# Attention and a 4-bit feed-forward on one core: ScalarE's table pieces and copy of sums moved behind the step's last exponentials

**Profile.** How to read it: one execution, slowest core, us unless ns; L and a number is a source line. 1 busy time by engine, 2 the same in 40 slices (tenths; PEclk the granted TensorE clock), 3 DMA queues, 4 the chain that set the end, 5 groups by cost and what they waited for, 6 DMA issues and landing times. The chain is left out here.

```text
span 1234.6 us, 17703 instructions
## 1 busy us (share of the span) xinstructions
PE 1153.5 (93%) x6640; PEld 385.6 (31%) x6640; DVE 824.3 (67%) x976; ACT 736.0 (60%) x1384; POOL 246.3 (20%) x195
## 2 busy tenths in 40 slices
PE   4499997899999999999999999888999999999998
PEld 2144431222222222222222222113444444444443
DVE  6465477989999999999999999941421331331231
ACT  2434336988999989999999899895310320320220
POOL 1443241252222202312123122230700000000000
PEclk9899997999999999999999999999999999999999
DMA  7145523233140322313313114014220010020000
GB/s 250 43 120 147 130 76 96 62 92 108 53 139 19 121 62 61 111 47 90 93 45 112 53 53 134 16 44 163 76 77 26 0 68 34 0 68 34 0 0 34
DMA packets 63649, 91.16 MB, mean 74 GB/s; under 512 B 24880, under 2 KB 33360, under 8 KB 63584
## 3 DMA queue, kind: packets, MB, share of 16 engines
q1 hardware_dynamic: 55600, 64.57, 17.1%
q0 software_dynamic: 6176, 25.37, 6.8%
q10 hardware_dynamic: 1808, 0.35, 0.2%
HBM read 64.25 MB, written 25.75 MB: 73 GB/s over the span
## 5 line engine op out<-in xcount | busy, mean ns | idle before, releaser
L118 DVE TENSOR_REDUCE negmax<-psM 128x1 f32<-128x1024 f32 x512 | 602.8, 1219 | 32.8 <-PE psM L109 28.1
L785 ACT ACTIVATE probs<-psE 128x512 f32<-128x512 f32 x1024 | 529.0, 607 | 56.4 <-PE psE L891 56.3
L891 PE MATMUL psE<-qa,ka 50*128 50x512 f16 x1024 | 310.4, 386 | 20.4 <-ACT probs L785 14.2
L109 PE MATMUL psM<-ka,qa 48*128 48x512 f16 x1024 | 299.2, 385 | 21.5 <-DVE negmax L118 18.1
L903 PE MATMUL psV<-probs,va 128*17 128x512 f32 x2048 | 274.4, 603 | 0.0
L891 PEld LDWEIGHTS psE<-qa,ka 50*128 50x128 f16 x1024 | 76.2, 94 | 339.2 <-ACT probs L785 297.5
L1015 ACT ACTIVATE gated<-psG,sc 128x512 f32<-128x512 f32 (+1 forms) x44 | 30.2, 687 | 211.8 <-PE psU L1087 211.8
L1087 PE MATMUL psG<-xT,wgu 128*128 (+1 forms) x528 | 121.1, 379 | 1.8 <-DVEq L1029 1.8
L1087 PE MATMUL psU<-xT,wgu 128*128 (+1 forms) x528 | 121.1, 379 | 0.0
L1099 PE MATMUL psD<-wd,hT 128*128 128x512 f16 (+1 forms) x528 | 115.3, 379 | 0.0
L1036 DVE SCALAR_TENSOR_TENSOR h<-psU,sc,gated 128x512 f32<-128x512 f32 (+1 forms) x44 | 32.9, 748 | 113.1 <-ACT gated L1015 113.1
(11 more groups left out here) (101 smaller groups left out, 715.7 us busy)
## 6 DMA issues: line engine op xcount, KB each, us to landing
qk_dram<-parts SPq DMA_DIRECT2D x32, 256.0 KB, 2.1
sums_dram<-pv_out SPq DMA_DIRECT2D x32, 256.0 KB, 2.6
qa<-qk_dram SPq DMA_DIRECT2D x96, 64.0 KB, 2.3
ka<-qk_dram SPq DMA_DIRECT2D x96, 64.0 KB, 2.3
qw<-in_L_ffn_qweight_gu POOLq DMA_DIRECT2D x8, 688.0 KB, 5.5
v_dram<-vst SPq DMA_DIRECT2D x16, 272.0 KB, 3.5
va<-v_dram SPq DMA_DIRECT2D x16, 272.0 KB, 3.1
xin<-in_L_attn_x SPq DMA_DIRECT2D x4, 1024.0 KB, 9.8
```

What stands on the lines that cost most here:

```text
L109: ins = nc.tensor.matmul(t["psM"][:, r % 2, h * BANK:(h + 1) * BANK], qa[row:row + SPLIT, par, pair, q0:q0 + P], ka[row:row + SPLIT, par, ...
L118: nc.vector.tensor_reduce(t["negmax"][:, (r // PASS) % 2, r % PASS:r % PASS + 1], t["psM"][:, r % 2], axis=AX.X, op=ALU.max, negate=True). ...
L785: nc.scalar.activation(probs[:, k % 3, i], psE[:, exp_slot(k, i) % RING], ACT.Exp, scale=HD ** -0.5).then_inc(ring_free, 1)
L891: nc.tensor.matmul(psE[:, ring_slot(exp_slot(k, i))], ka[row:row + AUG, par, pair, s * P:(s + 1) * P], qa[row:row + AUG, par, pair, half * ...
```

**Timings so far.**

- time, median of 3 runs: 1236.43 us (1234.93 to 1237.39)
- the profiled execution's own time: 1236.43 us
- its span in the profile: 1234.6 us
- PE busy: 1153.5 us (93%)
- DVE busy: 824.3 us (67%)
- ACT busy: 736.0 us (60%)
- POOL busy: 246.3 us (20%)

**Reference program.**

```python
xn = _layernorm(x, axis=-1)                       # x: 2 x 1024 x 512, fp32
x = x + attn(xn) + ffn(xn)

# attn: 32 heads of 16
qkv = xn @ attn_qkvw + attn_qkvb
scores = jnp.einsum('bhqd,bhkd->bhqk', q, k) * scale
probs = jax.nn.softmax(scores, axis=-1)
ctx = jnp.einsum('bhqk,bhkd->bhqd', probs, v)
return ctx @ attn_ow + attn_ob

# ffn: weights from packed 4-bit values, INTER = 1376
w_gu = sc[g_idx] * (wq - zq[g_idx])
inter = jnp.einsum('bsh,hf->bsf', xn, w_gu)
h = jax.nn.silu(gate) * up
return jnp.einsum('bsf,fh->bsh', h, w_d)
```

**Patch.** In each of the 256 steps of ScalarE's attention program, the third and fourth exponential of the next step (`exps(k + 1, 2, HG)`) now come ahead of the pieces of the feed-forward weights and of `copy_sums`, and `copy_sums` comes last, behind the pieces. The copy of the rows of maxima (`copy_rows`) stays between the second and third exponential. No instruction is added or removed, and the waits of each stay as they are.

```diff
                     exps(k + 1, 0, 2)
                 if s == ROWS_AT and u + 1 < UNITS:
                     copy_rows(u + 1)
-                if s == 0 and u > 0:
-                    copy_sums(u - 1)
+                if k + 1 < STEPS:
+                    exps(k + 1, 2, HG)
                 for e, item, (_, value_at, high_at) in items(n, n == ITERS - 1):
                     if now in value_at:
                         centred_value(e, item, value_at.index(now), len(value_at))
                     if now in high_at:
                         high_part(e, item, high_at.index(now), len(high_at))
-                if k + 1 < STEPS:
-                    exps(k + 1, 2, HG)
+                if s == 0 and u > 0:
+                    copy_sums(u - 1)
             copy_sums(UNITS - 1)
```

**Effect.** Slower: a run takes 1.2% more time than it did.

The changed kernel takes 1249.31 us, median of 4 runs (1248.33 to 1253.16), beside 1236.47 us (1234.93 to 1237.39) for the kernel before: a ratio of 1.0115, 95% interval 1.0086 to 1.0145, so 1.15% slower.

A forecast was written before the change was run, and what follows sets the result against it. Three engines run almost in lockstep, VectorE with 576.9 us of maxima and only 24.2 us idle. Late copy 11 us plus pieces 5 us make 16, taken as 12 after hiding: 1248 us, between 1237.5 and 1258.

The forecast's parts named there:

- 0.36 us more at each of 31 boundaries, 11 us: Copy behind the fourth exponential: next unit's first weighted sum starts 0.66 us late against 0.30 before, 11 us in all.
- VectorE's own extra work hides some, 4 us: Attention stage: splitting maxima and unpacking on VectorE would make TensorE wait anyway, so of 16 us lost 12 us count.
- about 15 boundaries have a piece ahead of the copy, 0.3 us each, 5 us: Unit boundaries where a table piece now runs ahead of the copy: an estimated 0.3 us more each, 5 us.
- the pieces cost the same in both places: ScalarE's steps: a table piece fills the idle 0.31 us and pushes the rest out, before the third exponential or behind the fourth.
- The rival on the fast side: TensorE issues one more step's scores, VectorE loses half its 24.2 us idle, score buffers cover the copy: 1225 us; faster 0.10.

**Why the prediction was right, and where its sum was not.**

The prediction was 1248 us against 1249.31 measured. The mechanism was right. That the number came so close is partly luck, since its terms were off by amounts that cancelled.

**Main cause.** The copy of a unit's sums moved behind two more exponentials of ScalarE, and the next unit's first weighted sum on TensorE must wait for it, with the score tiles for VectorE queued behind that sum. In the changed kernel TensorE waits 22.3 us for the copy, in 31 waits, against none before. VectorE has hardly any slack (in the kernel before it was busy 386.9 of the 400 us from 400 to 800, TensorE 383.1), and it now stands idle ahead of its maxima 39.0 us instead of 24.2. Moving the copy alone made the kernel slower by a ratio of 1.0095; putting it back early, with all else as changed, gave 0.9952. With the late copy cut to an eighth of its columns, 0.376 us shorter, a unit (the time from one copy to the next, about 20 us) became 0.37 us shorter, and the ratio fell from 1.0115 to 1.0032.

**The step "0.36 us more at each of 31 boundaries, 11 us": right in kind, too small.** With the copy alone moved, three of four units grew by 0.55 us. The prediction measured from ScalarE's third exponential, and took the weighted sum to start at the copy's end. It starts 0.15 us behind it (530.36 to 530.51), so the weighted sums at such a boundary are 3.13 us apart, 0.75 over the undisturbed 2.38, where 0.66 was forecast; and the old place had cost 0.20 (2.58 us), not 0.30. The fourth unit, whose boundary has a table piece, grew by 0.18 us only: the piece had already stretched that boundary to 2.95 us before, and the late copy takes it to 3.13 us, as everywhere. The mean is 0.46 us; 23 boundaries at 0.55 and 8 at 0.18 make 14 us.

**The step "VectorE's own extra work hides some, 4 us": not borne out.** In the middle of the stage nothing is hidden: units without a piece grew by the whole 0.55 us that TensorE lost at their boundary (3.13 against 2.58 us).

**The step "about 15 boundaries have a piece ahead of the copy, 0.3 us each, 5 us": wrong count, price about right.** One unit in four shows it, 20.99 us against 20.61 when the copy goes ahead of the piece. That is 0.38 us at 8 boundaries, 3 us. Of ScalarE's pieces, only the first high part of a large item falls on a unit's first step, once in four units, and in the last four the second of the value pieces.

**The step "the pieces cost the same in both places": right where no copy is near, wrong beside an early copy.** With the pieces behind the fourth exponential and the copy early, the kernel takes 1233.21 us, ratio 0.9952, and four units take 79.84 us instead of 80.20. The gain sits in the one unit of four whose boundary has a piece (19.73 against 20.12 us). There copy and piece both stood ahead of the third exponential, and the piece no longer adds to the stall. The other three are within 0.03 us of before. With the copy late the pieces' place gives nothing: 20.51 us a unit with the pieces ahead of the third exponential or behind the copy.

**The rival on the fast side did not happen.** It had TensorE issue one more step of scores before it blocked, and VectorE lose half of its 24.2 us of idle time. The idle time rose to 39.0 us, since TensorE blocks at the weighted sum first, ahead of those scores. Even with the copy early it was 24.4 us.

**Is it ScalarE's time at that place, and not the wait?** With the copy early, an added 0.644 us instruction at the late place that nobody waits for costs 0.17 us a unit on average; the copy in that place costs 0.55 us more than an early one. In units without a piece the instruction costs at most 0.09 us. So at most a third is ScalarE's time.

**From units to the time.** The terms as measured, 14 + 3 us, make 17 us over 31 boundaries, and the medians differ by 12.8 us. In the two profiled executions the 22 steady units (from 324.29 to 765.35 us before, 324.14 to 776.99 after) account for 11.8 us. Of the rest, the five units ahead of them are 2.4 us longer, the three behind them 0.8 us shorter, the last 6.5 us longer at a lower clock (last section), and the first copy came 2.5 us earlier. One of the three had 22.38 us before and 20.64 us after, and over all the kernels measured here it lies between 20.27 and 23.86 us, so what the stage's ends give back is not shown to be an effect of the change.

**What to carry to other kernels.**

Place a copy that frees an accumulator by who waits for it, not by its own engine's gaps: here a copy of 0.6 us, moved behind two exponentials, cost 0.55 us each time, while an instruction of the same length that nobody awaits cost at most 0.09 us in the same gap. Where another piece already stood in that gap, the awaited copy cost 0.92 us and the other instruction 0.48, so the gap itself has a size too. Work whose waiter has slack is what to move behind the exponentials; doing only that half of the change made the kernel slightly faster (0.9952). Price such a move at the engine that waits, from the start of one of its waiting instructions to the next, with the 0.15 us from the end of the copy to that start counted in.

**What the runs showed of the hardware.**

The granted clock of TensorE can fall near the end of attention, in some executions and not in others. The changed kernel's profiled execution lost about 6 us so in the last unit: from its last copy but one to its last it took 23.82 us against 17.37 before. Its windows (us; busy us and instructions of PE, PEld, DVE, ACT and POOL; then the granted clock as a share of full speed, DMA share, GB/s):

```profile
840.00:850.00 10.00, 8.79 (x36) 1.13 (x36) 0.00 (x0) 6.92 (x15) 1.27 (x1) 0.59 0.07 26
850.00:860.00 10.00, 9.48 (x35) 1.04 (x34) 0.00 (x0) 5.70 (x13) 1.16 (x1) 0.50 0.00 0
860.00:870.00 10.00, 8.18 (x41) 2.84 (x41) 1.26 (x1) 2.92 (x4) 0.00 (x0) 0.88 0.27 87
```

The granted clock is 0.50, the lower of its two levels (1.2 GHz). Before it fell, TensorE had run without the scores for the maxima, which end earlier, and was busy 8.22 of the 10 us from 830 on. The kernel before was busy no more (7.75 of the 10 us from 830 on) and kept the full clock. With the copy alone moved late that unit took 24.01 us, and with the copy late but ahead of the pieces 16.66 us, so a late copy does not decide it. The executions of the kernel before differ as well: on one chip its executions lay between 1234.15 and 1240.3 us at a mean clock of 0.982 to 0.989, and others between 1243.68 and 1249.13 us at 0.971 to 0.978. What decides it in one execution was not found. The lesson for reading: with a spread of this size, unit lengths from the middle of the stage, which repeated to about 0.01 us, separated kernels that the times alone could not.
